# Shifted rows for a feed-forward norm: by transfers and a GpSimd copy in place of two transpositions and ScalarE copies

**Profile.** One profiled execution on the slowest core, in us unless ns is written; L12 is line 12 of the kernel. 1 busy time (PEld: TensorE's weight loads), 2 busy tenths in 40 slices (PEclk: granted clock), 3 DMA queues, 4 the chain that ended last, 5 costly groups with the idle time before them and its releaser, 6 DMA issues.

```text
span 4048.2 us, 95788 instructions
## 1 busy us (share of the span) xinstructions
PE 3393.0 (84%) x40151; PEld 2035.3 (50%) x40152; DVE 2619.0 (65%) x5256; ACT 2396.3 (59%) x4766; POOL 969.6 (24%) x543
## 2 busy tenths in 40 slices
PE   4787898888889898888889898888889898888876
PEld 3266445454554545454554545454454546454554
DVE  7311567767666767767666767667766667667654
ACT  1442365766656565766656575766657575756654
POOL 2511112222222212222222212222222212222222
PEclk8699599999989899999989999999999898999998
DMA  5244101110000101011000101010100101010000
GB/s 168 81 141 138 34 18 29 26 29 26 25 25 13 29 21 29 26 29 26 25 24 12 29 21 29 26 29 26 29 21 12 29 22 28 26 29 26 4 12 3
DMA packets 130505, 139.73 MB, mean 35 GB/s; under 512 B 17972, under 2 KB 112542, under 8 KB 129566
## 3 DMA queue, kind: packets, MB, share of 16 engines
q1 hardware_dynamic: 120368, 104.77, 9.8%
q0 software_dynamic: 9712, 28.85, 2.3%
HBM read 80.87 MB, written 35.39 MB: 29 GB/s over the span
## 4 chain that ended last, share of the span: by engine, by line
PE 52%; DVE 20%; ACT 8%; issue 5%; POOL 3%; DMA 1%; SPq 0%; POOLq 0%; ACTq 0%; DVEq 0%
PE bank L967 5%; PE bank L980 4%; PE bank L354 4%; PE bank L1562 4%; PE bank L1518 3%; PE bank L951 3%; PE bank L1504 3%; PE bank L1475 3%; PE bank L1494 3%; ACT prob_a L1036 3%; PE bank L1213 3%; DVE nmax_a L1091 2%; PE bank L1485 2%; DVE nmax_a L1080 2%; PE bank L1461 2%
## 5 line engine op out<-in xcount | busy, mean ns | idle before, releaser
L1434 POOL TENSOR_TENSOR rn<-ss,minus_half 128x16 f32<-128x16 f32 x128 | 447.2, 3494 | 1598.6 <-DVE ss L1684 1598.5
L1036 ACT ACTIVATE prob_a<-bank 128x512 f32<-128x512 f32 x1024 | 586.3, 603 | 322.8 <-PE bank L980 318.8
L1091 DVE TENSOR_REDUCE nmax_a<-bank 128x1 f32<-128x512 f32 x768 | 510.8, 686 | 246.5 <-PE bank L951 239.7
L1580 ACT ACTIVATE area<-bank 128x512 f32<-128x512 f32 x640 | 353.3, 601 | 145.3 <-PE bank L1518 140.5
L980 PE MATMUL bank<-Qst_a,Kst_a 74*128 74x512 bf16 x1024 | 391.3, 401 | 43.5 <-DVE nmax_a L1091 33.8
L951 PE MATMUL bank<-Kst_a,Qst_a 72*128 72x512 bf16 x768 | 313.8, 409 | 37.7 <-ACT prob_a L1036 32.1
L967 PE MATMUL bank<-prob_a,V_a 128*9 128x512 f32 x2048 | 275.6, 611 | 40.5 <-ACT prob_a L1036 37.7
L1689 DVE TENSOR_TENSOR turn_f<-area,rotf 128x1024 f32<-128x1024 f32 x256 | 307.1, 1222 | 0.0
L1438 POOL TENSOR_TENSOR area<-turn_f,rn 128x1024 f32<-128x1024 f32 x128 | 243.8, 1905 | 244.7 <-DVE turn_f L1697 242.9
L1393 DVE TENSOR_REDUCE max_b<-bank 128x8 f32<-128x512 f32 x192 | 131.8, 687 | 212.5 <-PE bank L1213 210.4
L1701 DVE TENSOR_REDUCE nmax_f<-bank 128x4 f32<-128x512 f32 x256 | 170.6, 684 | 78.9 <-PE bank L1475 78.9
(11 more groups left out here) (288 smaller groups left out, 7290.1 us busy)
## 6 DMA issues: line engine op xcount, KB each, us to landing
Qst_a<-dq_a SPq DMA_DIRECT2D x192, 96.0 KB
Kst_a<-dk_a SPq DMA_DIRECT2D x192, 96.0 KB
dq_a<-prob_a SPq DMA_DIRECT2D x80, 128.0 KB, 2.4
dk_a<-prob_a SPq DMA_DIRECT2D x48, 128.0 KB, 2.4
area<-xs_d SPq DMA_DIRECT2D x39, 128.0 KB, 4.4
ys_d<-otok_f SPq DMA_DIRECT2D x39, 128.0 KB, 1.9
x_a<-in_x_in SPq DMA_DIRECT2D x16, 256.0 KB, 3.1
xs_d<-turn_f SPq DMA_DIRECT2D x4, 1024.0 KB, 10.0
```

Of the source, the lines that this page charges most:

```text
L1036: nc.scalar.activation(dst, bk.full(act, product)[0:rows, :], func, **kw).then_inc(a_emptied["act"], 1)
L1091: nc.vector.tensor_reduce(out=nmax_a[:, g, t, j:j + 1], in_=bk.full(dve, f)[:], op=ALU.max, axis=AX.X, negate=True).then_inc(emptied, 1)
L1434: nc.gpsimd.tensor_tensor(rn[:, t % 2], ss[:, t % 2], minus_half[:], ALU.pow).then_inc(f_root, 1)
L1580: ins = nc.scalar.activation(dst, fk.full(act, product)[rows, cols], func, **kw)
```

**Timings so far.**

| | before |
|---|---|
| median of 3 | 4040.39 us |
| lowest, highest | 4040.1, 4048.14 us |
| profiled execution: time | 4050.39 us |
| profiled execution: span | 4048.2 us |
| granted TensorE clock, mean | 0.923 |
| PE busy | 3393.0 us (84%) |
| DVE busy | 2619.0 us (65%) |
| ACT busy | 2396.3 us (59%) |
| POOL busy | 969.6 us (24%) |

**Reference program.**

```python
def shift_token(t):
    t1, t2 = jnp.split(t, 2, axis=-1)
    t2 = jnp.pad(t2, ((0, 0), (1, 0), (0, 0)))[:, :-1]
    return jnp.concatenate([t1, t2], axis=-1)

def _layer(x, wqkv, qs, ksc, wo, lg, lb, w1, b1, w2, b2):
    h = shift_token(x)
    ...                         # 8 heads of 64, window of 64
    x = x + o @ wo
    h = shift_token(x)          # the shift that the change touches
    mu = h.mean(-1, keepdims=True)
    var = h.var(-1, keepdims=True)
    h = (h - mu) / jnp.sqrt(var + 1e-05) * lg + lb
    h = h @ w1 + b1
    a, g = jnp.split(h, 2, axis=-1)
    h = a * jax.nn.gelu(g, approximate=False)
    x = x + h @ w2 + b2
    return x
```

**Change tried.** The new rows are put together in `slid_f`, a view of `mix_f` in SBUF. GpSimd copies the first 64 features of `x_f`, SP issues three transfers for the last 64: 127 partitions moved down by one, the first partition of tiles 1 to 3 from the last partition of the tile before, and zeros for the very first row. VectorE's norm waits for both and reads `slid_f`. The transpositions "fx" and "fback" and the two ScalarE copies per layer are gone, and the transposition "fnT" waits for a semaphore of its own. Several numbers in the tables of times are different.

```diff
-A_TIMES = ((14, 15, 106, 113), (4.4, 8.1, 103.6, 104.7))
+A_TIMES = ((14, 15, 106, 113), (2.7, 8.1, 103.6, 104.7))
...
@@ -310,6 +310,7 @@
 
         x_b, xn_b, x_f = sb("x_b", [P, NT, E]), sb("xn_b", [P, NT, E]), sb("x_f", [P, NT, E])
         s_b, mix_f = sb("s_b", [P, T]), sb("mix_f", [P, T])
+        slid_f = mix_f[:].rearrange("p (t e) -> p t e", e=E)
         stats_f, mv_f, rs_f = sb("stats_f", [P, NT, 6]), sb("mv_f", [P, NT, 2]), sb("rs_f", [P, 2, NT])
         xnT_f, hT_f = sb("xnT_f", [P, T]), sb("hT_f", [P, T])
         turn_f = sb("turn_f", [P, 4, T])
@@ -773,6 +774,7 @@
         f_sq, f_root, f_turned, f_rot = (sem(n) for n in ("f_sq", "f_root", "f_turned", "f_rot"))
         f_wo, f_mid = sem("f_wo"), sem("f_mid")
         f_x, f_w2, f_bias = ([sem(f"{n}{l}") for l in range(DEPTH)] for n in ("f_x", "f_w2", "f_bias"))
+        f_half, f_slid, f_norm = sem("f_half"), sem("f_slid"), [sem(f"f_norm{l}") for l in range(DEPTH)]
         f_tanh, f_out, f_stored = sem("f_tanh"), sem("f_out"), sem("f_stored")
 
 
@@ -809,7 +811,7 @@
                 plan_x += [(at + 15.5 + 0.3 * a, ("fprobT", l, t, a), ["act"]) for a in range(2)]
                 plan_x += [(at + 19 + 0.3 * a, ("fav", l, t, a), ["dve"]) for a in range(2)]
                 plan_x += [(at + 24.3, ("foT", l, t), ["act"])]
-            half += [(feed_slot(l, 1), ("fx", l), ["act"]), (feed_slot(l, 2.5), ("fback", l), ["dve"]), (feed_slot(l, 9), ("fnT", l), ["act"])]
+            half += [(feed_slot(l, 9), ("fnT", l), ["act"])]
             for c in range(len(HC)):
                 half += [(feed_slot(l, 11 + 2 * c), ("fg", l, c), ["act"]), (feed_slot(l, 11.4 + 2 * c), ("fa", l, c), ["dve"])]
             if l + 1 < DEPTH:
@@ -877,7 +879,7 @@
         PER = {}
         for per, group in ((1, (a_split, a_xn, a_var, a_rstd, h_mparts, a_pos, a_tanh, a_x1, b_xn, b_pool, b_mix, b_gate, b_var, b_rstd,
                                 f_tanh, f_out, *f_var, *f_rstd, *f_bias, *f_x)),
-                           (2, (f_mid,)), (len(HC), f_w2), (NT * DEPTH, (f_sq, f_root, f_turned, f_rot, f_wo)),
+                           (2, (f_mid, f_half)), (1, f_norm), (16 * 3 * DEPTH, (f_slid,)), (len(HC), f_w2), (NT * DEPTH, (f_sq, f_root, f_turned, f_rot, f_wo)),
                            (G - 1, (a_mparts,)), (G, (a_og,)), (4 * G, (a_av,)), (UNITS, (b_prob, b_av)), (UNITS // 2, (b_out,)),
                            (16, (a_x_in, *a_mrow, f_xn_kept, f_x_kept, f_s_kept, f_stored)), (32, (b_turned,)), (16 * NT, (a_y,)),
                            (SPILLED, (a_spill,)), (STACKED, a_stack)):
@@ -1149,6 +1151,15 @@
             sp.dma_start(x_b[:], x1_a[:]).then_inc(f_x_kept, 16)
             sp.wait_ge(*before.brought("wout", "act"))
             sp.dma_start(s_b[:], s_n[:]).then_inc(f_s_kept, 16)
+            yield from feed_sync(r, sp, 0)
+
+        def feed_sync(r, sp, l):
+
+            yield feed_slot(l, 1)
+            sp.wait_ge(*nth(r, f_mid, l + 1))
+            sp.dma_start(slid_f[1:P, :, E // 2:E], x_f[0:P - 1, :, E // 2:E]).then_inc(f_slid, 16)
+            sp.dma_start(slid_f[0:1, 1:NT, E // 2:E], x_f[P - 1:P, 0:NT - 1, E // 2:E]).then_inc(f_slid, 16)
+            sp.dma_start(slid_f[0:1, 0, E // 2:E], kT[0:1, 0, 0:E // 2]).then_inc(f_slid, 16)
 
         def b_tensor(r, pe, bk):
             yield 1
@@ -1415,6 +1426,7 @@
 
 
         def finish_sync(r, sp, row):
+            yield from feed_sync(r, sp, 1)
             yield FINISH + 3.5
             sp.wait_ge(*nth(r, f_out, 1))
             sp.dma_start(out[row, :, :].rearrange("o (n p) f -> p (o n) f", p=P), x_f[:]).then_inc(f_stored, 16)
@@ -1446,6 +1458,9 @@
                     yield from feed_gpsimd(r, pool, 0)
 
         def feed_gpsimd(r, pool, l):
+            yield feed_slot(l, 1)
+            pool.wait_ge(*nth(r, f_mid, l + 1))
+            nc.gpsimd.tensor_copy(slid_f[:, :, 0:E // 2], x_f[:, :, 0:E // 2]).then_inc(f_half, 1)
             yield feed_slot(l, 4)
             pool.wait_ge(*nth(r, f_var[l], 1))
             nc.gpsimd.tensor_tensor(rs_f[:, 1, :], rs_f[:, 0, :], minus_half[:, 0:NT], ALU.pow).then_inc(f_rstd[l], 1)
@@ -1543,14 +1558,8 @@
                     transposes(fk.take(pe, ("fnext", l)), x_f, inc=f_filled)
 
         def feed_tensor(r, pe, fk, l):
-            yield feed_slot(l, 1)
-            pe.wait_ge(*nth(r, f_mid, l + 1))
-            transposes(fk.take(pe, ("fx", l)), x_f, inc=f_filled)
-            yield feed_slot(l, 2.5)
-            pe.wait_ge(*fk.brought(("fx", l), "act"))
-            transposes(fk.take(pe, ("fback", l)), hT_f[:].rearrange("p (t q) -> p t q", q=P), inc=f_filled)
             yield feed_slot(l, 9)
-            pe.wait_ge(*fk.brought(("fback", l), "dve"))
+            pe.wait_ge(*nth(r, f_norm[l], 1))
             transposes(fk.take(pe, ("fnT", l)), xn_b, inc=f_filled)
             for c, (c0, n) in enumerate(HC):
                 yield feed_slot(l, 11 + 2 * c)
@@ -1645,8 +1654,6 @@
         def feed_scalar(r, act, fk, l):
             emptied = (f_emptied, y_emptied)[l]
             bring, shifted = f_bring(act, fk, emptied)
-            yield feed_slot(l, 1.5)
-            shifted(("fx", l))
             yield feed_slot(l, 10)
             bring(("fnT", l), xnT_f[:], ACT.Identity, scale=lng_s[:, l:l + 1], bias=lnb_s[:, l:l + 1])
             for c, (c0, n) in enumerate(HC):
@@ -1727,8 +1734,9 @@
             emptied = (f_emptied, y_emptied)[l]["dve"]
             flat = "p t e -> p (t e)"
             yield feed_slot(l, 3)
-            ps = fk.full(dve, ("fback", l))
-            yield from layernorm(feed_slot(l, 4), link, ps[:].rearrange("p (t e) -> p t e", e=E), xn_b, stats_f, mv_f, rs_f, emptied,
+            dve.wait_ge(*nth(r, f_half, l + 1))
+            dve.wait_ge(*nth(r, f_slid, 16 * 3 * (l + 1)))
+            yield from layernorm(feed_slot(l, 4), link, slid_f, xn_b, stats_f, mv_f, rs_f, f_norm[l],
                                  f_var[l], f_rstd[l], r + 1)
             for c, (c0, n) in enumerate(HC):
                 yield feed_slot(l, 12 + 2 * c)
```

**Forecast.** TensorE and ScalarE were taken to bound the kernel together where the change acts. Both layers' terms summed to about 1 us gained a sequence, 16 us of 4040 over 16 sequences: 4024 us, range 4000 to 4047 us.

**Effect.** The kernel now needs 2.7% more time.

| kernel | median, us | against before, same chip | interval, 95% |
|---|---|---|---|
| before | 4044.27 (8 runs) | | |
| after | 4153.38 (8 runs) | 1.0271 | 1.0253 to 1.0289 |

The change made the kernel 2.7% slower, by 109 us. A gain of 16 us was forecast.

What follows compares the result with a forecast made beforehand.

Steps and rivals of the forecast that it cites:

- The landing of the transfer: Layer 0: the new transfer was to land in 3.5 to 4 us, starting the norm 0.5 to 1 us later.
- The attention beside layer 0's norm: Layer 0: attention about 1 us sooner; with the later norm, the layer may gain 0 to 1 us or lose tenths.
- strongest way to a slower kernel: Layer 0's norm 1 us or more later, TensorE stuck behind its transposition: 4056 us; slower by over 0.2% had 0.15.
- Layer 1 hides its transfers: Layer 1: statistics come 19.8 us after x_f, hiding transfers; freed ScalarE and TensorE time worth 0.5 to 1 us.
- The removed work: Both layers, per sequence: sixteen transpositions about 1.8 us of TensorE, four ScalarE copies about 2.1 us; less than half shows.

**Why the prediction was wrong.**

The main cause of the 109 us is one transfer of layer 0. The 127 partitions that move down by one go through one DMA engine of sixteen, and SP's next issue is held for 6.5 us behind them, so that layer 0's norm starts about 7 us later in each sequence. With that transfer cut into 112 and 15 partitions, in both layers, and nothing else changed, the kernel took 4043.6 us instead of 4153.4: 110 us back.

- **The landing of the transfer.** The prediction took 2.4 us from a transfer of 128 KB over 128 partitions and made it 3.5 to 4 us for the small pieces, so that the norm of layer 0 would start 0.5 to 1 us later. This is the step that failed. The wait of the statistics in layer 0 went from 2.92 to 9.65 us, 6.7 us later. The estimate scaled the size and the number of pieces, and not the number of DMA engines that the shape gets. In the stretch the mean busy share of the 16 DMA engines was 6%, which is one of sixteen, at about 18 GB/s; with the cut it reached nine tenths and about 190 GB/s with the same pieces, and the wait was 4.3 us.
- **The attention beside layer 0's norm was to run about 1 us sooner.** It did not help, because the streams are one static order. ScalarE waited 8.70 us for a product that stood behind the late norm's transposition. The prediction had this as its strongest way to a slower kernel, and gave it 1 us a sequence; it came to 10.
- **What was not in the sum.** TensorE idled for 7.75 us and its granted clock fell from 1.00 to 0.50, which made its next work 2.9 us longer. VectorE's four steps that write the normalized rows took 2.05 us instead of 1.37, as their source now lies in SBUF and GpSimd was at work on its addition there; with that addition moved behind the norm they took 1.11 us. The feed-forward half of layer 0 grew from 20.15 to 30.54 us in the sequence read: 6.7 us of wait, 0.7 us of those steps and 2.9 us of TensorE's slower clock are 10.3 of the 10.4.
- **Layer 1 hides its transfers, and the freed time is worth 0.5 to 1 us there.** Right in all sequences but the last, where no other work covers the transfers and the statistics waited 9.63 us. With the transfers in layer 1 only, and the new tables of times, the kernel took 3994.8 us, 13 us less than the old kernel with the new tables, 0.8 us a sequence. The runs of the two almost touch (3978 to 4002 us against 4003 to 4016), and the 13 us are what is left after about 7 us lost in the last sequence, so the size is only roughly known.
- **The tables.** The prediction did not price the new order of instructions. The old kernel with nothing but the new tables took 4008.3 us against 4042.0 in 16 runs of the old one beside it: a gain of 34 us. The changed kernel has the same tables, so their gain hides part of what layer 0's transfers cost.
- **The removed work.** ScalarE was busy 42 us less, where the prediction counted 34. TensorE was busy 20 us less, where it counted 1.8 us a sequence or 29 us, but that is near by luck. With the transpositions taken from layer 1 alone TensorE was busy 22 us less at the same mean clock (3345.5 against 3367.6 us), so both layers may be worth about 44 us by this estimate, and the slower clock behind the late norm took part of it back. Neither mattered much, as the loss is in waits and in what follows from them.

So the change is three in one, measured as one was put on top of the other: the new tables 34 us faster, layer 1's transfers 13 us faster, layer 0's transfers 159 us slower. Of these 159 the cut gives back 110. The later addition of the bias gave back 27 more, over both layers. After both, the kernel (4016.8 us) is still 22 us above the one with layer 0's transpositions (3994.8 us). The trace has reasons for it, a wait of 4.3 us for 2.9 and a TensorE clock of 0.89 instead of 1.00 in the stretch behind it, but no run took them apart.

**What to carry to other kernels.**

Before a transfer takes the place of on-chip work, look at the count of its slowest dimension (here the partitions) as well as its bytes: a shift by one makes 127 of 128, and 112 + 15 moved the same rows with a wait of 4.3 us instead of 9.7. Put a transfer where the consumer comes late anyway (layer 1 here), and not where one engine's static order holds work of others behind it (layer 0). And when a change redraws the order of the work too, run the new order on the old kernel by itself.

**What the runs showed of the hardware.**

- The issue of a DMA can block. SP took 6.4 to 6.5 us to issue a transfer of 0.8 KB behind one of 127 partitions and 508 pieces, in all 32 cases, and 0.7 us for the same transfer behind the cut ones. In this stretch, with one of 16 DMA engines busy, pieces of 256 bytes moved at about 18 GB/s, or 255 packets in 3.6 us.
- A norm's step on VectorE (128 x 128, f32, subtract and scale) took 0.40 us from PSUM, with GpSimd's addition on SBUF running beside it, and 0.33 us from SBUF. But from SBUF the one that met GpSimd's addition of 1.26 us took 1.28 us. With the addition moved behind the norm none took over 0.35 us. This agrees with the Trainium skill (SBUF — State Buffer, "Who interferes with whom"), by which VectorE steps like these can take a pair of SBUF ports that they share with GpSimd, and whoever comes second waits until the first instruction ends. So moving an operand from PSUM to SBUF can make a slower kernel with the same instruction.
- TensorE's granted clock was 1.00, fell to 0.50 while it idled behind the late norm, and was at 0.80 on average over the 15 us that followed. A wait of 6.7 us thus cost 2.9 us more in slower matmuls.
